# Casting the experts' weights in pieces of 768 columns, and four staging tiles for y

### Which function is being tuned?

```python
Q, K, V = x @ W_Q.T, x @ W_K.T, x @ W_V.T            # 16 heads of 64
y = softmax(causal(Q @ K.T / 8)) @ V
x = layernorm(x + y @ W_O.T)
normed = rmsnorm(x, norm_weight)
w, idx = top_k(softmax(normed @ router_weight.T), 2); w = w / w.sum()
for e in range(8):                                    # HID = 2816, DIM = 1024
    gate, up = split(normed @ gate_up_weight[e].T)
    moe += combine[e] * ((silu(gate) * up) @ down_weight[e].T)
x = layernorm(x + clip(alpha, -0.5, 2.0) * moe)
```

### Which lines change?

One cast, still one transfer, is described as 8 pieces of 768 columns by 128 rows in place of 128 whole rows. The staging tiles for y go from two to four, with a semaphore for each, and a window uses the tile of its own number.

```diff
-    ystg = [place(f"ystg{i}", [128, 512], BF16) for i in range(2)]
+    ystg = [place(f"ystg{i}", [128, 512], BF16) for i in range(4)]
...
-    d_yst = [sem(f"d_yst{i}") for i in range(2)]
+    d_yst = [sem(f"d_yst{i}") for i in range(4)]
...
-            g.dma_start(out=wbf[i * 128:(i + 1) * 128, :], in_=wpk[i // NCH, i % NCH, :, :]).then_inc(d_pc[i % 4], 16)
+
+            g.dma_start(out=wbf[i * 128:(i + 1) * 128, :].rearrange("p (s n) -> s p n", s=8),
+                        in_=wpk[i // NCH, i % NCH, :, :].rearrange("p (s n) -> s p n", s=8)).then_inc(d_pc[i % 4], 16)
...
-                         in_=ystg[(j * 4 + w) % 2][:, :]).then_inc(d_yst[(j * 4 + w) % 2], 16)
+                         in_=ystg[w][:, :]).then_inc(d_yst[w], 16)
...
-        sp.wait_ge(d_yst[0], 16 * 2 * (NH - 1))
-        sp.wait_ge(d_yst[1], 16 * 2 * (NH - 1))
+        for w in range(4):
+            sp.wait_ge(d_yst[w], 16 * (NH - 1))
...
-                if n >= 2:
-                    v.wait_ge(d_yst[n % 2], 16 * (n // 2))
-                yo_ = ystg[n % 2][r0:r0 + 64, :]
+                if j >= 1:
+                    v.wait_ge(d_yst[w], 16 * j)
+                yo_ = ystg[w][r0:r0 + 64, :]
```

More of the change, by code:

```diff
@@ L851, in normalize @@
             w, hh = UNITS[u][:2]
-            k, n = j * 8 + w * 2 + hh, j * 4 + w
+            k = j * 8 + w * 2 + hh
             r0 = hh * 64
```

### Where does the old version spend its time?

One profiled execution on the slowest core, in us unless ns is written; L12 is line 12 of the kernel. 1 busy time (PEld: TensorE's weight loads), 2 busy tenths in 40 slices (PEclk: granted clock), 3 DMA queues, 4 the chain that ended last, 5 costly groups with the idle time before them and its releaser, 6 DMA issues.

```text
span 3090.9 us, 38183 instructions; the slowest of 8 cores (3053.6 to 3090.9 us)
## 1 busy us (share of the span) xinstructions
PE 2204.3 (71%) x11447; PEld 1099.7 (36%) x11447; DVE 882.6 (29%) x2301; ACT 902.4 (29%) x1307; POOL 607.1 (20%) x642
## 2 busy tenths in 40 slices
PE   5288879779698352565434435989898989898991
PEld 3134435344353110353111212434343444343440
DVE  6143334333443101333201101223232222222323
ACT  0067657567586360111000000111111111111114
POOL 0000000000000000111212222434343443343440
PEclk9689889889899685666666677999999999998996
DMA  8675797965911999698977788261717172726116
GB/s 138 77 84 66 95 106 93 123 77 83 117 42 24 112 121 186 204 176 186 148 118 113 110 106 262 64 212 18 245 29 245 22 233 40 246 45 225 25 22 224
DMA packets 98832, 375.71 MB, mean 122 GB/s; under 512 B 58319, under 2 KB 62031, under 8 KB 82000
## 3 DMA queue, kind: packets, MB, share of 16 engines
q0 software_dynamic: 80288, 313.98, 56.7%
q1 hardware_dynamic: 18352, 59.29, 6.4%
HBM read 1017.12 MB, written 187.76 MB: 390 GB/s over the span
## 4 chain that ended last, share of the span: by engine, by line
PE 53%; DMA 25%; another core or an unknown queue 8%; DVE 6%; issue 5%; ACT 3%; POOL 1%; DVEq 0%; SPq 0%; ACTq 0%; POOLq 0%
PE ps L657 19%; PE ps L678 10%; DMA xacc<-yo,yidx 7%; DMA yst<-ystg 7%; PE ps L546 6%; PE ps L563 6%; DMA xg<-xs,xidx 4%; PE ps L524 3%; DMA wbf<-wpk 2%; PE ps L517 2%; PE ps L609 2%; DMA qa<-bnd 2%; PE ps L520 2%; DMA xot<-xo 1%
## 5 line engine op out<-in xcount | busy, mean ns | idle before, releaser
L657 PE MATMUL ps<-wres,xTb 128*128 128x512 bf16 x3432 | 836.6, 388 | 26.0 <-DMA wres<-wbf,widx 25.0
L717 ACT ACTIVATE pt<-ps 128x1024 bf16<-128x1024 f32 (+1 forms) x576 | 550.0, 975 | 378.4 <-PE ps L546 373.9
L411 POOL DMA_INDIRECT wres<-wbf,widx x418 | 415.5, 994 | 877.9 <-PE ps L678 742.3
L775 ACT ACTIVATE sil<-ps 128x256 f32<-128x256 f32 x429 | 165.2, 385 | 1306.9 <-PE ps L657 1306.8
L657 PEld LDWEIGHTS ps<-wres,xTb 128*128 128x128 bf16 x3432 | 341.0, 100 | 442.6 <-issue 62.7
L678 PE MATMUL ps<-wres,hidT 128*128 128x512 bf16 x1716 | 451.2, 386 | 0.0
L1123 DVE TENSOR_TENSOR hid<-sil,ps 128x256 bf16<-128x256 f32 x429 | 180.7, 421 | 915.6 <-ACT sil L775 914.5
L546 PE MATMUL ps<-qa,ka 65*128 65x512 bf16 (+3 forms) x1280 | 338.1, 354 | 123.3 <-DMA qa<-bnd 114.5
L563 PE MATMUL ps<-pt,vb 128*128 128x512 bf16 (+3 forms) x1280 | 338.3, 355 | 8.2 <-DVE pt L844 2.5
L666 PE MATMUL ps<-idb,hid 128*128 128x128 bf16 x858 | 119.5, 221 | 228.6 <-DVE hidT L1129 225.3
L517 PE MATMUL ps<-xTt,wqk 128*128 128x512 bf16 x512 | 151.6, 396 | 132.7 <-DVE ka L806 104.9
(11 more groups left out here) (158 smaller groups left out, 1325.8 us busy)
## 6 DMA issues: line engine op xcount, KB each, us to landing
wbf<-wpk POOLq DMA_DIRECT2D x88, 1536.0 KB, 45.9
wres<-wbf SPq DMA_DIRECT2D x11, 1536.0 KB, 22.9
xTt<-xw POOLq DMA_DIRECT2D x8, 1024.0 KB, 35.7
xot<-xo SPq DMA_DIRECT2D x16, 512.0 KB, 11.2
xacc<-hbuf SPq DMA_DIRECT2D x16, 512.0 KB, 25.7
ld<-xacc SPq DMA_DIRECT2D x16, 512.0 KB, 7.4
out<-fo SPq DMA_DIRECT2D x16, 512.0 KB, 6.2
wres<-wbf,widx POOLq DMA_INDIRECT x418, 2.1
```

The lines of the kernel that those rows point to most:

```text
L411: g.indirect_dma_start(out=wres[:, c * CW:(c + 1) * CW], out_offset=None, in_=wbf[0:(min(b + 1, E - 1) + 1) * NCH * 128, :], in_offset=bas ...
L657: mm = pe.matmul(pb[n % 3][:, :], xTb[b % 2][:, dc * 128:(dc + 1) * 128], wres[:, c * CW + dc * 512:c * CW + (dc + 1) * 512], start=(dc == ...
L717: act.activation(p2[:, :, 0:wd], s2[:, :, 0:wd], AF.Exp).then_inc(s_exp, 1)
L775: act.activation(sil[s % 3][:, :], pb[s % 3][:, 0:256], AF.Silu).then_inc(s_sil, 1)
```

### What were the times without the change?

| | us |
|---|---|
| median of 3 runs | 3124.47 (3112.81 to 3350.6) |
| the profiled execution | 3092.48 |
| its span on the slowest core | 3090.9 |
| TensorE matmul busy | 2204.3 (71%) |
| VectorE busy | 882.6 (29%) |
| ScalarE busy | 902.4 (29%) |
| GpSimd busy | 607.1 (20%) |

### Did it help?

Change in run time: -3.6%.

The changed kernel took 3043.65 us in the median of four runs (2998.44 to 3155.13), the kernel before 3118.64 us (3109.89 to 3350.6). The ratio is 0.9635, with a 95% interval of 0.9587 to 0.9682: faster by 3.65%, about 114 us (3.65% of 3118.64).

The account below looks back on a forecast made before the run. TensorE in attention was taken to be held up by small transfers queued behind the experts' casts. 3124 - 270 + 75 gives about 2925 us, without any loss 2855; 2900 was taken, range 2790 to 3040.

Parts of the forecast that it names:

- the waits in attention go: In attention, TensorE's waits behind K's evacuation, for the bounds and for the loading of y shrink: 270 us removed.
- 105 us for y: In attention, TensorE's five waits of about 21 us behind VectorE's evacuation of K, 104.9 us in all, go.
- 100 for the bounds: In attention, shorter pieces leave 15 of the 114.5 us that TensorE waits for the bounds.
- 65 for the loading of y: TensorE's wait for the loading of y, begun only when the last stores have landed, keeps 25 of 89.6 us.
- the four tiles remove the 105 us whatever the casts do: In attention, four staging tiles make y wait for a store about 125 us earlier, so the 104.9 us go.
- 75 us return: Some 75 us come back: 10 us a block of the experts for shorter pieces, 0 to 30 for the routing.
- 0 to 30 of them in the projection and the routing: More of the same casts run beside the routing, which costs 0 to 30 us there.
- shorter pieces cost 10 us more at each of six blocks: The experts' first six blocks, waiting about 18 to 19 us each for a cast, lose 10 us a block more.
- A halving of the casts' rate: Eight times as many pieces halve the casts' rate, stretching pairs and blocks: about 3620 us; slower by over 2% had 0.06.

### Why was the prediction right in direction and gave twice the gain?

Forecast were 2900 us, 219 less than the 3118.64 of before, with a range of 2790 to 3040. The ratio of 0.9635 is 114 us, about half, and puts the changed kernel near 3005 us, inside the range. In the profiles the first projection of y, which ends attention, starts 276 us earlier, where 270 were forecast; the projection and the routing gave 116 of them back and the experts' stage 38, where 75 were forecast for both.

**The main cause.** Small transfers no longer wait so long behind the casts, because a cast goes in pieces. With the pieces alone, two staging tiles left as they were, the kernel took 2987.0 us against 3116.19, ratio 0.9613, the same as the whole change (0.9635) within the intervals. There a store of y lands after 14.1 us in the median, where it took 39.7, the waits for the bounds fall from 114.5 to 39.1 us (37.6 with both parts), and the loading of y, which held TensorE for 89.6 us, holds it no more.

The packet counts say how long the casts' packets were. From the page of the profile of the kernel before, and then of the changed one:

```profile
DMA packets 98832, 375.71 MB, mean 122 GB/s; under 512 B 58319, under 2 KB 62031, under 8 KB 82000
```

```profile
DMA packets 274832, 376.07 MB, mean 127 GB/s; under 512 B 148429, under 2 KB 242253, under 8 KB 262224
```

Packets of 8 KB and more fell from 98832 - 82000 = 16832 to 274832 - 262224 = 12608, that is by 4224, or 48 for each of 88 casts. A cast of 1.57 MB thus went in 48 packets of about 33 KB, although it was written as 128 rows; that rows which follow each other without a gap on both sides were joined is the likely reason, and no run tests it. Now it goes in 2048 packets under 8 KB. The single packet records of the two traces agree: before, 4224 packets of 32768 bytes, with a median of 4.53 us each; with the pieces none of these, but 90112 of 1536 bytes with a median of 0.135 us, and 90112 more of 4 bytes than before.

How the long packets held up a store can be worked out by estimate. A store of y has 128 packets of 1 KB, eight for an engine if 16 engines share them evenly, and eight turns behind a packet of 4.53 us are 36 us, near the 39.7 measured. The Trainium skill's page "DMA: Bandwidth & Descriptors", in "Queues, rings and completion order", says that a DMA engine takes turns between queues at the granularity of packets. The trace agrees in direction: the bytes are the same within 0.1%, the packets are shorter, and the store lands in 14 us. The 14 us do not follow if each packet of the profile is a turn of its own, for eight turns behind packets of 0.135 us would be about 1 us: in the changed kernel's records some four to nine packets of the casts pass for each packet of a store. What sets the 14 us is not shown. Nor does a run separate the length of the packets from the rest of what the new description of a cast may change, such as which engines carry it, which the records do not name.

**That the waits in attention go: right.** The sum was 105 us for y, 100 for the bounds and 65 for the loading of y, 270 in all; the first projection of y starts 276.3 us earlier. That the sum came so near is in part luck: the bounds gave 77 us (114.5 - 37.6), 23 less than forecast, and the loading of y 87 (89.6 - 2.5), 22 more, and the two misses cancel.

**That the four tiles remove the 105 us whatever the casts do: the wait goes, but the time does not.** With the tiles alone there is no wait for a tile, but TensorE then stops at the bounds for 183.6 us in place of 114.5, and the kernel took 3054.1 us, ratio 0.9803. With the pieces the tiles are not needed: before, TensorE could work for some 20 us after a store was issued, until it missed the tile, and a store that lands in 14 us stays within that.

**That 75 us return, 0 to 30 of them in the projection and the routing: wrong, and this is the step that failed.** The forecast saw that more casts would run there, but priced them at 30 us at most. The projection and the routing lost 116.3 us. Attention ended earlier but the casts did not: 14 of them are issued from the last pair of heads on, which at 12.9 us each (1.57 MB at 122 GB/s, the rate of the slices before in which casts ran alone) are 180 us of DMA by estimate. Before, they had from about 992 us, when that pair could begin, to the first projection of y at 1218.8, a stretch of 227 us that was so long because TensorE waited in it for the bounds and for y. Now they have 104 us (838.6 to 942.5), and the rest of them runs beside the projection and the routing: GpSimd issued the last of the 14 at 1157.3 us before, 61 us ahead of the first projection of y, and now at 1110.9, 168 us behind it. The DMA share there is 0.99 against 0.82, and its loads of `xot` take 20.2 us from issue to landing in the median, against 10.5. With those 14 casts cut to an eighth the same stretch took 283.4 us, against 401.5 with them whole and 285.2 before the change, and the whole kernel 2885.73 us: near the 2900 forecast, but by leaving work out. So the routing pays for the casting that the shorter attention has no room for.

**That shorter pieces cost 10 us more at each of six blocks: about right in size, for a reason that is not shown.** The experts took 53 us more up to a point in the seventh block, the whole stage 37.7 us more. The forecast of 10 us a block for all six blocks rested on waits of 18 to 19 us for a cast; the chain of the kernel before has four of these, not six, and in the changed kernel four of 28 to 34 us, about 13 us more each. Casting is a little slower in small pieces. From 104 to 276 us, early in attention, the mean of slices 6 to 21 of 40 is 115 GB/s before and 112 now, small transfers included; in later stretches with casts always under way it is 117 GB/s before (1000 to 1180 us) and 110 now (430 to 745 us). This is the DMA of the changed kernel from 104 to 276 us, in 40 slices, and then the two later stretches, before and now (stretch, length, busy us and instructions of PE, PEld, DVE, ACT and POOL, PE clock, DMA share, GB/s):

```profile
GB/s 61 137 137 99 115 117 91 121 103 114 115 98 126 127 113 102 107 112 114 107 121 111 104 89 94 95 68 30 140 108 121 120 117 97 136 113 97 110 133 83
```

```profile
1000.00:1180.00 180.00, 71.77 (x324) 27.22 (x324) 14.13 (x33) 76.79 (x90) 5.05 (x10) 0.71 1.00 117
...
430.00:745.00 315.00, 303.38 (x1694) 155.78 (x1693) 142.60 (x301) 242.92 (x273) 22.32 (x22) 0.99 1.02 110
```

But up to the same activation the blocks took 479 us with the tiles alone, where casts are whole rows, 525 with the pieces alone and 501 with both, against 448 before, in one profile each. What share the slower casts have in this is open. A halving of the casts' rate, which the forecast named as the strongest way to a slower kernel, did not come: by these stretches the loss is 2 to 6%.

**The clock played a small part.** The mean granted clock of the stretch up to the first projection of y rose from 0.87 to 0.96. Before, it fell while TensorE was idle for some 21 us, as these slices of the kernel before show, during and after one of the five waits (the same columns):

```profile
300.00:304.00 4.00, 0.00 (x0) 0.00 (x0) 0.00 (x0) 0.00 (x0) 0.51 (x1) 1.00 1.29 139
304.00:308.00 4.00, 0.00 (x0) 0.00 (x0) 0.00 (x0) 0.00 (x0) 0.00 (x0) 0.55 1.21 135
...
320.00:324.00 4.00, 4.00 (x11) 1.47 (x11) 3.70 (x10) 1.81 (x3) 0.00 (x0) 0.50 1.14 127
```

After the idle time TensorE works on at 0.50, the level of 1.2 GHz. But its busy time up to the first projection of y is 829.81 us before and 825.44 after, so this was worth some 4 us.

### What carries over to other kernels?

Where small transfers share the DMA engines with large background copies, count the packets on the page of the profile before adding buffers: a contiguous copy may go in far longer packets than its rows suggest, and cutting it up can free every small transfer at once, where a buffer frees one and uncovers the next wait. Then ask what the background work does with the time that is saved: if its total is fixed and the DMA engines are full, the stage that moves up runs into it, and the gain is what is left after that.

### What was not expected of the hardware?

A DRAM to DRAM cast written as 128 rows of 24 KB went in 48 packets of 32768 bytes, and in pieces of 768 columns in 2048 packets: 1024 of 1536 bytes and 1024 of 4 bytes. For 43 times as many packets the rate fell only from 117 to 110 GB/s in stretches with casts always under way, and from 115 to 112 in an earlier one. GpSimd's time to issue a cast rose from 0.51 to 1.07 us for eight times as many pieces, while it waited 952 us in all for earlier casts before it could issue later ones.
